# A degree histogram in two halves, with the setup around it reordered (graph layer and expert layer, one core)

**Profile.** One profiled execution on the slowest core, in us unless ns is written; L12 is line 12 of the kernel. 1 busy time (PEld: TensorE's weight loads), 2 busy tenths in 40 slices (PEclk: granted clock), 3 DMA queues, 4 the chain that ended last, 5 costly groups with the idle time before them and its releaser, 6 DMA issues.

```text
span 1713.5 us, 38405 instructions
## 1 busy us (share of the span) xinstructions
PE 1167.9 (68%) x12217; PEld 1006.4 (59%) x12218; DVE 862.1 (50%) x2724; ACT 630.4 (37%) x1628; POOL 935.6 (55%) x930
## 2 busy tenths in 40 slices
PE   0665025777777777777767777777852988888885
PEld 0665014566666666565656566665641877777775
DVE  6665713344444445555555544444457545545553
ACT  2920401333333333333333333333330555455553
POOL 0101177777777777777777777777523223232331
PEclk9999998777777778777777777777785999999998
DMA  5000634555555554444444444444310122222120
GB/s 178 2 1 0 197 104 119 154 151 156 151 158 155 153 151 128 123 123 122 124 123 123 123 124 128 127 130 129 108 40 18 55 54 61 56 58 61 52 62 20
DMA packets 136591, 175.75 MB, mean 103 GB/s; under 512 B 64111, under 2 KB 99530, under 8 KB 136421
## 3 DMA queue, kind: packets, MB, share of 16 engines
q0 software_dynamic: 44800, 123.90, 25.1%
q1 hardware_dynamic: 88564, 49.59, 10.2%
q10 hardware_dynamic: 3184, 1.75, 0.3%
HBM read 149.02 MB, written 26.61 MB: 102 GB/s over the span
## 4 chain that ended last, share of the span: by engine, by line
POOL 36%; issue 24%; PE 12%; DVE 12%; DMA 8%; ACT 4%; DVEq 1%; POOLq 1%; SPq 0%; ACTq 0%
POOL arena L523 35%; DMA arena<-tok_scratch,gring 6%; PE bkC L1201 4%; ACT accT L718 4%; DVE accT L786 4%; PE bkH L1396 3%; DMA arena<-g_scratch,idx 1%; DVE arena L835 1%; PE bkH L1293 1%; DVE arena L1162 1%; DVE arena L1157 1%; PE bkC L1255 1%; DVE arena L1145 1%; DVE accT L1109 1%; DVEq L1153 1%
## 5 line engine op out<-in xcount | busy, mean ns | idle before, releaser
L523 POOL DMA_INDIRECT arena<-g_scratch,idx x784 | 777.6, 992 | 273.8 <-issue 273.2
L1243 PE MATMUL bkA<-woh,arena 128*128 128x64 f16 x3136 | 164.0, 218 | 330.5 <-DMA arena<-g_scratch,idx 327.3
L1243 PEld LDWEIGHTS bkA<-woh,arena 128*128 128x128 f16 x3136 | 146.0, 114 | 372.9 <-issue 280.4
L890 DVE TENSOR_TENSOR accT<-bkA,accT 128x128 f32 x196 | 57.2, 292 | 299.8 <-PE bkA L1246 276.0
L575 POOL DMA_INDIRECT out<-arena,sring x56 | 57.0, 1017 | 249.0 <-DVE arena L1162 150.7
L1293 PE MATMUL bkH<-arena 128*128 128x128 f32 x1536 | 184.2, 278 | 0.0
L1293 PEld LDWEIGHTS bkH<-arena 128*128 128x128 f32 x1536 | 175.1, 192 | 9.9 <-issue 9.8
L1278 PE MATMUL bkE<-arena,lT 128*128 128x256 f32 x392 | 177.4, 632 | 0.0
L662 ACT ACTIVATE sqj<-emb 128x256 f32<-128x256 f32 x49 | 20.4, 416 | 353.6 <-DVE emb L918 353.6
L1278 PEld LDWEIGHTS bkE<-arena,lT 128*128 128x128 f32 x392 | 121.3, 324 | 26.1
L1145 DVE TENSOR_SCALAR arena<-accT,scale 128x512 f16<-128x512 f32 x112 | 55.6, 496 | 160.1 <-ACT accT L718 155.3
(11 more groups left out here) (242 smaller groups left out, 1955.2 us busy)
## 6 DMA issues: line engine op xcount, KB each, us to landing
arena<-g_scratch,idx POOLq DMA_INDIRECT x784
tok_scratch<-xcat SPq DMA_DIRECT2D x49, 256.0 KB, 2.4
big<-wd SPq DMA_DIRECT2D x16, 512.0 KB, 4.0
g_scratch<-arena SPq DMA_DIRECT2D x7, 896.0 KB, 4.1
big<-x SPq DMA_DIRECT2D x6, 1024.0 KB
xin<-x SPq DMA_DIRECT2D x48, 128.0 KB
xcat<-x SPq DMA_DIRECT2D x48, 128.0 KB
idx<-src_idx SPq DMA_DIRECT2D x196, 2.0 KB
```

Of the source, the lines that this page charges most:

```text
L523: pool.indirect_dma_start(rows_h[:, s, j * 2 * D:(j + 1) * 2 * D], None, g_dram[:, :], bass.IndirectOffsetOnAxis(idx[:, s, j:j + 1], 0)).t ...
L1243: mm(segp[s % 2][:, h, :], rows_h[:, s, at:at + P], woh[:, s % 2, j, :], start=j + a == 0, stop=j + a == ET)
```

**Starting point.**

| what | before |
|---|---|
| time, median of 3 runs (lowest to highest) | 1718.11 us (1715.21 to 1720.44) |
| span of the profiled execution | 1713.5 us |
| busy: TensorE, VectorE, ScalarE, GpSimdE | 1167.9, 862.1, 630.4, 935.6 us |
| first work of VectorE on the source list | at 11.78 us |
| first high one-hot; last histogram product ends | at 21.41 us; at 166.3 us |
| first row scaled (ScalarE); last row scaled (VectorE) | at 177.66 us; at 202.4 us |
| first gather of the edge loop | at 212.85 us |
| busy in the edge loop's gathers, 784 of them | 777.6 us |

**Task.**

```python
out_deg = jnp.maximum(jax.ops.segment_sum(ones, src, num_segments=n), 1.0)   # 100000 edges, 6250 nodes
t1 = feat @ W1                                                               # feat = layernorm(x), 256 wide
msg = t1[src] + feat[src] * feat[dst] @ W2
msg = msg / (jnp.sqrt(out_deg[src]) * jnp.sqrt(out_deg[dst]))[:, None]
agg = jax.ops.segment_sum(msg, dst, num_segments=n)
...
x = x + embed            # then x = x + ffn(layernorm(x)): GELU layer, softmax gate, the chosen one of 8 experts
```

**Patch.** The low one-hots are built and used in two halves of 64 values, each with a buffer of its own: VectorE fills one half while TensorE multiplies the other, and a product has 64 weight columns in place of 128, so there are eight groups of 196 products instead of four. The loops over chunks are written out, and the copies of a chunk ahead of its one-hots are gone. The source list is loaded first, then x with a semaphore for each part, so ScalarE starts its sums on the first part; the edge lists come last, and their tables are made between chunks of the histogram. The check of the windows runs once behind the histogram. GpSimdE zeroes the count row ahead of the sums and, from the end of the seventh group of products, only the first 6272 of 13312 accumulator columns; ScalarE zeroes the other 7040, one seventh behind each group of scaled rows. Weights and the first index columns are loaded from SyncE's queue ahead of the stores. A few constant conversions of VectorE move behind the scaled rows, and several small tiles share one buffer.

```diff
+HLO = NLO // 2
...
-        bins_lo = accT[:, :, :].rearrange("p h w -> p (h w)")[:, 0:NLO * HT // 2].bitcast(BF16)\
-            .rearrange("p (b t) -> p b t", t=HT)
+        nat_f = [nat(k).rearrange("p (b c) -> p b c", b=NB) for k in (0, 1)]
+
+        acc_flat = accT[:, :, :].rearrange("p h w -> p (h w)")
+        HALF = HLO * HT // 2
+        bins_lo = [acc_flat[:, m * HALF:(m + 1) * HALF].bitcast(BF16).rearrange("p (b t) -> p b t", t=HT)
+                   for m in (0, 1)]
+        zero_a = acc_flat[:, 0:HALF]
+        zero_b = acc_flat[:, HALF:]
...
-            sp.wait_ge(pads_set, 4)
+            sp.wait_ge(hist_pad, 1)
+            sp.dma_start(hist_i[:, 0:HR], src[0:P * HR].rearrange("(p c) -> p c", p=P)).then_inc(hist_in, 16)
+            sp.dma_start(hist_i[0:NE - P * HR, HR:HR + 1], src[P * HR:NE].rearrange("(p c) -> p c", c=1))\
+                .then_inc(hist_in, 16)
+            for c in range(6):
+                sp.dma_start(xs[:, 8 * c:8 * c + 8, :],
+                             x[8 * c * P:8 * (c + 1) * P, :].rearrange("(t p) d -> p t d", p=P)).then_inc(x_in[c], 16)
+            sp.wait_ge(pads_set, 3)
+            sp.dma_start(xs[0:LASTN, NT - 1, :], x[(NT - 1) * P:N, :]).then_inc(x_in[6], 16)
...
+            for dst_t, src_t in (
+                (gb_sb[:, :], gnn_b.partition_broadcast(P)),
+                (b1_sb[:, :], b1.rearrange("(c p) -> p c", p=P)),
+                (wg_sb[:, :, :], wg.rearrange("(c p) e -> p c e", p=P)),
+                (bg_sb[:, :], bg.partition_broadcast(P)),
+            ):
+                sp.dma_start(dst_t, src_t).then_inc(weights_in, 16)
+            sp.wait_ge(hist_used, 2 * HC + 1)
+            for dst_t, src_t in (
+                (gw_sb[:, 0:KD, :], gnn_w1.rearrange("(k p) n -> p k n", p=P)),
+                (gw_sb[:, KD:2 * KD, :], gnn_w2.rearrange("(k p) n -> p k n", p=P)),
+                (w1_sb[:, :, :], w1.rearrange("(k p) n -> p k n", p=P)),
+            ):
+                sp.dma_start(dst_t, src_t).then_inc(weights_in, 16)
+
+
+            sp.wait_ge(dst_ready, 1)
+            for s in range(PER):
+                sp.dma_start(idx[:, s, :], src_idx[:, s * ET:(s + 1) * ET]).then_inc(idx_in[s], 16)
...
+            pool.memset(hist_i[:, HR:NET], -1).then_inc(hist_pad, 1)
+            pool.memset(xs[:, NT - 1, :], 0.0).then_inc(pads_set, 1)
             pool.memset(nat_i[0][:, NB - 1, :], -1).then_inc(pads_set, 1)
             pool.memset(nat_i[1][:, NB - 1, :], -1).then_inc(pads_set, 1)
-            pool.memset(hist_i[:, HR:NET], -1).then_inc(pads_set, 1)
...
+            pool.memset(cnt_row[:, :], 0.0)
             wait_count(pool, sums_done, 1)
             pool.tensor_scalar(nmean[:, :], ssum[:, :], -1.0 / D, None, ALU.mult).then_inc(mean_ready, 1)
 
-            pool.memset(cnt_row[:, :], 0.0)
-            wait_count(pool, hist_used, HC + 1)
-            pool.memset(accT[:, :, :], 0.0).then_inc(acc_zero, 1)
+            wait_count(pool, hist_used, 2 * HC)
+            pool.memset(zero_a, 0.0).then_inc(acc_zero, 1)
...
+                if t % 8 == 0:
+                    act.wait_ge(x_in[t // 8], 16)
...
+            ZN = KD * ACCW - HALF
+            ZP = -(-ZN // (NT // GC))
...
-            act.wait_ge(hist_used, HC + 1)
-            for dst_t, src_t in (
...
-                act.dma_start(dst_t, src_t).then_inc(weights_in, 16)
+                zp = slice(c * ZP, min((c + 1) * ZP, ZN))
+                ins = act.activation(zero_b[:, zp], zero_col[:, 0:1].to_broadcast([P, zp.stop - zp.start]), ACT.Copy)
+            ins.then_inc(acc_zero, 1)
...
+            def bins_high(c):
+                for q in range(NHI):
+                    dve.tensor_scalar(bins_hi[:, c % 2, q, :], hist_hi[:, c * HT:(c + 1) * HT], float(q), None,
+                                      ALU.is_equal)
+
+            def bins_low(c, m):
+                if c:
+                    dve.wait_ge(hist_used, 2 * c + m)
+                for q in range(HLO):
+                    ins = dve.tensor_scalar(bins_lo[m][:, q, :], hist_lo[:, c * HT:(c + 1) * HT], float(m * HLO + q),
+                                            None, ALU.is_equal)
+                ins.then_inc(hist_oh, 1)
...
+            for c in range(HC):
+                bins_high(c)
+                bins_low(c, 0)
+                if c == 2:
+                    table((bkT, bkE), 0, src_idx, 0.0)
+                    table(bkH, 1, dstf, -1.0)
+                    dve.sem_inc(dst_ready, 1)
+                bins_low(c, 1)
+                if c == 1:
+                    dve.wait_ge(edges_in, 6 * 16)
+                    for k in (0, 1):
+                        dve.tensor_copy(nat_f[k], nat_i[k]).then_inc(nat_ready, 1)
...
-            def hist_chunk(c, half):
-                chunk_own.at(c * HIST_OWN)
-                chunk_own(dve.tensor_copy(lo_c[:, :], hist_lo[:, bass.ds(c * HT, HT)]))
-                chunk_own(dve.tensor_copy(hi_c[:, :], hist_hi[:, bass.ds(c * HT, HT)]))
-                for q in range(NHI):
-                    dve.tensor_scalar(bins_hi[:, half, q, :], hi_c[:, :], float(q), None, ALU.is_equal)
-                dve.wait_ge(hist_used, c + 1)
-                for q in range(NLO):
-                    ins = dve.tensor_scalar(bins_lo[:, q, :], lo_c[:, :], float(q), None, ALU.is_equal)
-                ins.then_inc(hist_oh, 1)
...
-            with pe.Fori(0, HC // 2) as c:
-                for half in (0, 1):
-                    pe.wait_ge(hist_oh, 2 * c + half + 1)
+            for c in range(HC):
+                for m in (0, 1):
+                    pe.wait_ge(hist_oh, 2 * c + m + 1)
                     for t in range(HT):
-                        ins = mm(bkC[:, 0:NHI], bins_lo[:, :, t], bins_hi[:, half, :, t], start=False, stop=False,
-                                 skip_group_check=True)
+                        ins = mm(bkC[m * HLO:(m + 1) * HLO, 0:NHI], bins_lo[m][:, :, t], bins_hi[:, c % 2, :, t],
+                                 start=False, stop=False, skip_group_check=True)
                     ins.then_inc(hist_used, 1)
+                if c == 1:
+                    edge_tables()
+                if c == 2:
+                    pe.wait_ge(dst_ready, 1)
+                    mm(bkL[:, 0:NG], row0[:, :], dstf[:, 0:NET:ET], start=True, stop=True).then_inc(base_bc, 1)
```

More of the change, by code:

```diff
@@ L153, in build @@
         acc1 = accT[:, 1, :]
-        nat = lambda k: work[0:BR, k * NB * P:(k + 1) * NB * P]
+        tile_bufs = sb("tile_bufs", [P, 2 * NB * P])
+        nat = lambda k: tile_bufs[0:BR, k * NB * P:(k + 1) * NB * P]
         nat_i = [nat(k).bitcast(I32).rearrange("p (b c) -> p b c", b=NB) for k in (0, 1)]
-        nat_f = [nat(2 + k).rearrange("p (b c) -> p b c", b=NB) for k in (0, 1)]
-        bins_lo = accT[:, :, :].rearrange("p h w -> p (h w)")[:, 0:NLO * HT // 2].bitcast(BF16)\
-            .rearrange("p (b t) -> p b t", t=HT)
+        nat_f = [nat(k).rearrange("p (b c) -> p b c", b=NB) for k in (0, 1)]
[5 more added lines that the diff above has]
+        zero_b = acc_flat[:, HALF:]
         bins_hi = arena[:, 0:2 * (NHI * HT // 2)].bitcast(BF16).rearrange("p (s b t) -> p s b t", s=2, t=HT)
@@ L171, in build @@
         iota_f = sb("iota_f", [P, P])
-        lo_c = sb("lo_c", [P, HT], BF16)
-        hi_c = sb("hi_c", [P, HT], BF16)
         lim_i = sb("lim_i", [P, NG], I32)
@@ L181, in build @@
         ones_f = sb("ones_f", [P, 1], F16)
-        woh = sb("woh", [P, 2, ET, WIN], F16)
+        woh = tile_bufs[:, 6 * D:7 * D].bitcast(F16).rearrange("p (b j w) -> p b j w", b=2, j=ET)
         ssum = sb("ssum", [P, NT])
@@ L196, in build @@
         xin = sb("xin", [P, D])
-        fu = sb("fu", [P, 2, D])
-        lT = sb("lT", [P, 2 * KD, P])
+        fu = tile_bufs[:, 2 * D:4 * D].rearrange("p (a d) -> p a d", a=2)
+        lT = tile_bufs[:, 4 * D:6 * D].rearrange("p (q n) -> p q n", q=2 * KD)
         emb = sb("emb", [P, D])
@@ L201, in build @@
         sqj = sb("sqj", [P, D])
-        xcat = sb("xcat", [P, 2 * D])
+        xcat = tile_bufs[:, 0:2 * D]
+        zero_col = sb("zero_col", [P, 1])
         junk = [xin[:, :], emb[:, :], emb2[:, :], sqj[:, :]]
@@ L292, in build @@
         segp = [b[:, 0:KD * WIN].rearrange("p (h w) -> p h w", h=KD) for b in bkA]
-        pads_set = sem("pads_set"); edges_in = sem("edges_in"); x_in = sem("x_in"); weights_in = sem("weights_in")
+        pads_set = sem("pads_set"); hist_pad = sem("hist_pad"); edges_in = sem("edges_in"); x_in = [sem(f"x_in{c}") for c in range(7)]; weights_in = sem("weights_in")
         consts = sem("consts"); pool_own = sem("pool_own"); dve_own = sem("dve_own")
@@ L299, in build @@
         sums_done = sem("sums_done"); mean_ready = sem("mean_ready"); sd_x = sem("sd_x"); scales = sem("scales")
-        hist_oh = sem("hist_oh"); hist_used = sem("hist_used"); hist_in = sem("hist_in")
-        deg_read = sem("deg_read"); slow_own = sem("slow_own"); act_own = sem("act_own"); hist_own = sem("hist_own")
```

(91 more changed lines are left out.)

**Outcome.** Run time went up by 2.4%.

The kernel became slower: 1758.82 us (median of 4 runs, 1757.45 to 1761.28) against 1717.64 us for the kernel before (4 runs, the three of the table above and one more, 1715.21 to 1720.44), a ratio of 1.0237 with a 95% interval of 1.0212 to 1.0261. The profiled execution has a span of 1758.2 us, 44.7 us more than before.

A forecast was written before the change was run, and what follows sets the result against it. The prediction took the histogram, with VectorE and TensorE in turn, to bound the kernel up to the first gather; 1718 - 52 (histogram) - 9 (scale multiplication) + 2 (ScalarE's zeroing) = 1659 us, range 1646 to 1678.

The forecast's parts named there:

- The bound: Histogram: VectorE and TensorE, working in turn before, would overlap; VectorE's 86 us would set the end, near 114 instead of 166 us.
- The pace of a 64-column product: Histogram products on TensorE: 50 to 60 ns each instead of 97, so 10 to 12 us for each half.
- The rival that was named: Histogram: 64 strided columns load as slowly as 128, eight groups of 19.03 us, about 1727 us; slower had chance 0.06.
- The smaller terms: Around the histogram: first one-hot near 13 us, scale multiplication some 9 us less, ScalarE's zeroing some 2 us more.
- The first one-hot: Start of the histogram on VectorE: expected near 13 us, after the source list and the count row's zeroing.
- The scale multiplication: After the histogram, 49 columns: 9.46 us before, some 9 us less because GpSimdE's zeroing would be over earlier.
- ScalarE's zeroing: In the seven groups of scaled rows: lengthens them by some 2 us in all.
- what the setup gains or loses: From the first gather on the loop is unchanged, so the setup's gain should arrive nearly whole at the end.

**Why the prediction was wrong.**

The prediction was 1659 us, faster; the measured time is 1758.8 us, slower. **Main cause:** products with 64 weight columns come 122 to 123 ns apart, not 50 to 60, and the change doubles their number, so TensorE alone is busy with the histogram for 191.9 us (1568 products), where VectorE and TensorE in turn had needed 145 us. With the 64 columns alone taken back (128 in one buffer, all else of the change kept) the kernel took 1698.9 us; with the halves kept and 128 columns loaded in each product it took 1717.5 us. Half the columns, at twice the step, thus cost 41 us against the full width, at the same number of products, and the doubled number, less what the overlap saves, another 19 us.

- *The bound:* VectorE and TensorE did work in turn before, and now they overlap, as forecast, so the longer of the two sets the end. Only the longer one was TensorE and not VectorE: VectorE waited 61.2 us for it, and TensorE was busy from 26.2 us to 221.75 us.
- *The pace of a 64-column product, 50 to 60 ns: the step that failed.* It was read from the edge loop, where 128 columns came 60 ns apart and one column 48. The columns of those operands lie side by side in memory; the histogram's columns, weights and moving ones, lie 196 elements apart, and its weights are then 64 wide. In a run whose products were cut into sixteen groups, each with another width or step, 128 weight columns at a step of 98 elements took 98 ns a product, 127 took 220 and 64 took 114: the full width has a fast load that 64 columns do not get. At the histogram's step, 196, each of the 64 costs about 1.9 ns, 123 to 125 ns in all; so of the 25 ns a product that are lost against 128 columns some 16 are the width and the rest the wider step. With both operands side by side 64 columns took 33 ns a product: the price of 50 to 60 ns could hold for operands that lie as in the edge loop, not for these. The Trainium skill, "TensorE: Matmul & The Clock Gate", section "Weight-path perf modes — Fast Weight Load (FWL) and DoubleRow", says that the fast load is on when the number of weights is 128 and the type is not FP32; these runs agree (98 against 220 ns). The Trainium skill, on the same page, "TensorE: Matmul & The Clock Gate", section "LDWEIGHTS (loading the stationary operand)", gives columns / 1.2 in ns for a load, 106 ns for 127 columns as an estimate from that page. 127 columns side by side agree with 108 ns (granted clock 0.50). 127 at a step of 98 elements, with 220 ns, do not, nor do 64 side by side, with 33 ns at a granted clock of 1.00 against 53 by the same estimate; the measurement decides.
- *What the prediction did not ask:* why the products of before took 97 ns. As far as the runs show, it was the 49 moving columns at their step: they took 96 to 98 ns with 128 weight columns at a step of 98 or side by side, and with 64 side by side, while moving columns side by side took 42 ns with 128 weight columns side by side. Halving the weights could not shorten that, and splitting the low values in two pays it twice. So even at the old pace the overlap brings nothing: 8 x 19 us on TensorE, and 1717.5 us measured against 1717.0 before.
- *The rival that was named,* eight groups at the old pace and 1727 us, was right in kind and had too low a price: the groups took 24 us each, not 19. With 128 columns loaded in each of the eight groups the old pace came true, the histogram ended at 181.8 us (182 was forecast for it) and the time was 1717.5 us. Slower was given 6 chances in 100, on the strength of the pace above.
- *The smaller terms held.* The first one-hot was to start near 13 us and started at 12.46. The scale multiplication went from 9.46 to 0.19 us (9 us less was forecast). ScalarE's zeroing was to add 2 us to the seven groups of rows, and that stretch grew by 0.6. Not forecast: the last store and the start of the gathers are 4.0 us shorter; that small loads were moved out of that stretch is a likely reason, not one that a run shows. The edge loop and what follows gained nothing and lost 1.9 us, so what the setup gains or loses did arrive at the end nearly whole, as was said.

**What to carry to other kernels.**

A price for a TensorE product may be taken from another loop only if weight width, the step between columns of both operands and the moving width are the same; ask first which of the two operands sets the pace. Splitting weights of 128 columns into halves can lose twice: the product count doubles, and at a step of 98 elements a load of 64 columns was slower than one of 128 (114 against 98 ns a product; with both operands side by side it was not, 33 against 42).

Three other ways to the overlap follow from this, and none was run in the whole kernel. One can split what is summed over, not the weight columns, so that the number of products stays. One can alternate the column groups from product to product, which needs both halves filled at a time: at the 66 ns measured, 1568 products would take 103 us, an estimate, still more than VectorE's 86. And one can lay both operands side by side, if that can be had at no cost elsewhere: 42 ns a product with 128 weight columns.

**What the runs showed of the hardware that was not expected.**

- 128 weight columns load faster than 64 when the columns lie apart: at a step of 98 elements a product took 98 ns against 114. Side by side, with the moving columns side by side too, it was 42 against 33. Two column groups of 64 at a step of 196, in turn, go at 66 ns a product where one alone goes at 125. The Trainium skill, "TensorEngine Tiling (Array Packing)", section "Key Properties", says that different tiles can execute loads and products in parallel; the run with sixteen groups, which these numbers are from, agrees.
- VectorE and GpSimdE held each other up in both directions. A VectorE shift of the index list, 0.57 us in the kernel before, took 6.08 in the changed one, from 5.74 to 11.82 us, beside GpSimdE's zeroing of the count row (5.33 to 11.39 us); it lies in the chain of waits. And a GpSimdE multiplication of 49 columns, 0.37 us in the kernel before, where VectorE had nothing to do just then, took 10.48 us while VectorE wrote one-hots without a pause. The latter made ScalarE wait 10.6 us, off the critical path. The Trainium skill, "SBUF — State Buffer", section "Terms", describes the port pair that the two share as an exclusive lock held for the full instruction; the shift beside the zeroing agrees with it. Why the multiplication waited through some 85 instructions of VectorE, to end 0.2 us behind the last of them, stays open. The two rows of the kernel before:

```profile
12.98 0.57 DVE L750 TENSOR_SCALAR big<-big 128x784 int32<-128x784 int32 x1
...
52.27 0.37 POOL L512 TENSOR_SCALAR nmean<-ssum 128x49 f32<-128x49 f32 x1 [47.34 <-ACTq L603]
```

- The granted clock of TensorE did not explain the pace. In the changed kernel it stood at 1.00, the level of 2.4 GHz, through the histogram. In these windows (stretch us, its length, busy us and count by engine, granted clock, DMA share, GB/s) the first is of the changed kernel, the next two are of the one with 128 columns in eight groups, the last two of the one with sixteen groups, 64 columns at a step of 196 both times:

```profile
26.20:121.60 95.40, 95.40 (x784) 95.40 (x784) 43.84 (x356) 48.64 (x165) 10.48 (x1) 1.00 0.04 8
...
60.00:100.00 40.00, 40.00 (x414) 40.00 (x413) 22.55 (x179) 25.41 (x68) 0.00 (x0) 1.00 0.01 2
...
145.00:180.00 35.00, 35.00 (x363) 35.00 (x362) 11.11 (x58) 0.00 (x0) 5.37 (x1) 0.50 0.01 2
...
26.00:38.00 12.00, 12.00 (x98) 12.00 (x98) 12.00 (x101) 3.71 (x18) 8.03 (x1) 1.00 0.31 58
...
180.60:192.60 12.00, 12.00 (x98) 12.00 (x98) 0.00 (x0) 0.00 (x0) 0.00 (x0) 0.50 0.00 0
```

With 128 columns in eight groups it fell from 2.4 GHz to 1.2 near 109 us, after TensorE had been busy without a gap since 25.9 us, and the products stayed 97 ns apart. In the run with sixteen groups it fell near 110 us, after the two groups with moving columns side by side, the transposes behind them and the first products with 8 moving columns; the 64 columns took 98 products in 12 us at either level. Several shapes were only measured at the lower level, among them the two column groups in turn, 127 columns side by side and 128 with 8 moving columns, so whether those would be quicker at the upper one stays open.
